# Attention's walk tables hold places in elements, with a table of its own for ScalarE, and both bucket tables lie in one tensor

## The chip, the cores and the metric

The kernel runs on one core of one Trainium2 chip. The metric is the device time of one launch in microseconds (us), the median of several runs. Engines are named as in the profile: PE is TensorE, DVE is VectorE, ACT is ScalarE, POOL is GpSimd (it issues the gathers and scatters with computed addresses), SP is SyncE (it issues the plain transfers).

## What is computed

A graph network of four layers on 6,250 nodes of 256 features and 100,000 edges. Each layer is applied to a normalised and rectified copy of `x` and added to it. Layers 0 and 2 are sums over neighbours with matrix products. Layers 1 and 3 are attention over the edges that end in each node:

```
# layer 1: 8 heads of 32, 8 relations; layer 3: 2 heads of 64
scores = leaky_relu(score_src[src] + score_dst[dst])
w      = exp(scores - segment_max(scores, dst)[dst])
out    = segment_sum(h[src] * w, dst) / segment_sum(w, dst)
```

## The kernel before

**Tiles, buckets, groups.** The edges are sorted on the chip by the node that they end in. Nodes are cut into NB = 49 buckets of 128. Each bucket's edges fill whole tiles of 128 edges, T = 832 tiles in all, padding included; the order of the tiles is data, not code. A table `tile_bucket`, one 32-bit number per tile, says which bucket a tile belongs to. Attention takes the tiles in NG = 52 groups of GA = 16. Its loop (`each_group`) is written out for CYCLE = 6 groups at a time and runs seven times, so groups 0 to 41 are in the loop; groups 42 to 51 are written out behind it with constant numbers. The function `attention` is built twice, as `l1a` (layer 1, 264 columns per edge row) and as `l3a` (layer 3, 130 columns).

**One group.** POOL gathers the rows of 16 tiles, one indirect DMA for each (L1081), into a ring of 3 groups (l1a) or 6 groups (l3a); in l1a it also scatters two pieces of another table (L1087). DVE computes scores, their running maxima over each node, and makes the 0/1 matrices `hot` and `hotT`; PE turns and spreads these (L1185 to L1206). ACT makes exponentials (`weigh`, L1109 and L1110), and DVE multiplies the gathered rows by them (`weigh_rows`, L1419). `shrink_first` (L1410) then scales what is left open from the group before. PE adds each tile into one of two open accumulators of `part` in PSUM (`sum_rows`, L1218). After every tile ACT runs `empty`: it copies a bank of `part` to a row of `sums` (L1126) and writes zeros into that bank (L1128). If the tile's bucket goes on in the next tile, that bank and that row are spare ones; else they are the real ones. PE waits before a tile until ACT has emptied as many tiles as that bucket needs (`emptied`).

**The order on each engine** is the order of the code; the engines meet only by semaphores. In one step of the loop, for group k, DVE runs scan, split and tops of group k+1, `make_scores(k + 2)`, which waits until group k+2 has landed, then `weigh_rows(k + 1)`, which waits for ACT's exponentials, and `shrink_first(k + 1)`. ACT runs in one step: four tiles of `empty`, the cast of `hot` (L1100), two tiles, two small copies, two tiles, `weigh(k + 1)`, eight tiles. POOL may gather a tile once PE has summed the tile whose place it takes.

**The table of the walk.** For each tile `order.walk` holds one number, `need * NEED + bank * BANK + from * EMPTY + to`, where `bank` is the accumulator that PE adds to (0 or 1), `from` the bank that ACT empties (0, 1, or 2 for the spare one) and `to` the row that it goes to. PE, ACT and DVE each load it to registers (`walk_of`) and take it apart in their own registers.
Of the kernel before, what the change touches and what calls it, by code (L numbers as in the profile page):

```python
# [15 lines left out]
NB = -(-N // P)  # L16
# [29 lines left out]
SHARE = 2  # L46
ASIDE = {"e0": 26, "s0p": 90, "s1p": 90, "l1x": 8, "l1f": 10, "n1": 32, "l1p": 300, "l1d": 38, "n2": 30, "l2p": 44, "l3f": 6, "l3w": 4}
BANKS = 2
EMPTY = 64
BANK = 256  # L50
NEED = 512
EPS = 1e-5
SCAT_HALVES = ((0, 6), (6, 11))
SG = 11
# [56 lines left out]
def sort_edges(nc, c, ends, t8_d, t11_d, alpha_d, rec_d, pads_d, todo_d, by_dst, by_src,  # L111
# [7 lines left out]
    with Box(nc, "so") as box:  # L119
# [60 lines left out]
        with nc.Block() as block:  # L180
# [78 lines left out]
            def _(dve):  # L259
# [93 lines left out]
                def tile_buckets(k, order):  # L353

                    dve.wait_ge(end_summed, k + 1)
                    nc.vector.tensor_copy(endT[:, :], ps_end[:, :])
                    nc.vector.tensor_copy(beforeT[:, :], ps_before[:, :])
                    dve.drain()
                    nc.vector.tensor_scalar(after[:, :], tile_no[:, :], endT[:, :], None, ALU.is_ge)
                    nc.vector.memset(order.tile_bucket[:, :], 0)  # L360
                    dve.drain().then_inc(after_ready, 1)
                    dve.wait_ge(bk_summed, k + 1)
                    nc.vector.tensor_scalar(order.ends[:, :], bucket_end[0:1, :], 1.0, None, ALU.add)
                    dve.drain()
                    nc.vector.memset(order.ends[:, NB - 1:NB], T + 1)
                    nc.vector.tensor_scalar(order.tile_bucket[:, 0:T // 2], ps_bk[0:1, :], float(NB - 1), None, ALU.min)
                    nc.vector.tensor_scalar(order.tile_bucket[:, T // 2:T], ps_bk2[0:1, :], float(NB - 1), None, ALU.min)
                    if order.follows is not None:
                        nc.vector.tensor_scalar(spread[:, 0:T // 2], ps_bk[:, :], float(NB - 1), None, ALU.min)
                        nc.vector.tensor_scalar(spread[:, T // 2:T], ps_bk2[:, :], float(NB - 1), None, ALU.min)  # L370
                        nc.vector.memset(order.follows[:, :, :], 0.0)
                        dve.drain()
                        for u in range(GA):
                            first = 1 if u == 0 else 0
                            nc.vector.tensor_tensor(order.follows[:, first:NG, u + 1],
                                                    spread[:, :].rearrange("p (g u) -> p g u", u=GA)[:, first:NG, u],
                                                    tile_before(spread, first, u), ALU.is_equal)
                        dve.drain()
                        nc.vector.tensor_scalar(order.follows[:, :, :], order.follows[:, :, :], 1.0, NEG, ALU.subtract, ALU.mult)
                        of = order.tile_bucket[:, 0:T]  # L380
                        goes_on, rest = after[0:1, :].bitcast(I32), spread[0:1, :].bitcast(I32)
                        nc.vector.memset(goes_on[:, T - 1:T], 0)
                        nc.vector.tensor_tensor(goes_on[:, 0:T - 1], of[:, 0:T - 1], of[:, 1:T], ALU.is_equal)
                        nc.vector.tensor_scalar(order.walk[:, :], of, BANKS - 1, None, ALU.bitwise_and)
                        dve.drain()
                        nc.vector.scalar_tensor_tensor(out=order.walk[:, :], in0=order.walk[:, :], scalar=float(EMPTY), in1=of,
                                                       op0=ALU.mult, op1=ALU.add)
                        dve.drain()
                        nc.vector.tensor_scalar(rest[:, :], order.walk[:, :], -1.0, float(EMPTY * BANKS + NB), ALU.mult, ALU.add)
                        dve.drain()  # L390
                        nc.vector.tensor_tensor(rest[:, :], rest[:, :], goes_on[:, :], ALU.mult)
                        dve.drain()
                        nc.vector.tensor_tensor(rest[:, :], order.walk[:, :], rest[:, :], ALU.add)
                        dve.drain()
                        nc.vector.tensor_scalar(order.walk[:, :], of, BANKS - 1, None, ALU.bitwise_and)
                        dve.drain()
                        nc.vector.scalar_tensor_tensor(out=rest[:, :], in0=order.walk[:, :], scalar=float(BANK), in1=rest[:, :],
                                                       op0=ALU.mult, op1=ALU.add)
                        dve.drain()
                        for at, need in ((0, ps_need), (T // 2, ps_need2)):  # L400
                            nc.vector.scalar_tensor_tensor(out=order.walk[:, at:at + T // 2], in0=need[:, :], scalar=float(NEED),
                                                           in1=rest[:, at:at + T // 2], op0=ALU.mult, op1=ALU.add)

                place(0, rec)
                for first, end in FRONTS:
# [529 lines left out]
    return table_of(nc, engine, order.walk, tile, n, (T + 1) * NEED - 1)  # L935

def scatter_part(c, box, n):
# [43 lines left out]
def attention(nc, tag, c, order, index, table, width, H, R, floor, near, sums, room, ring, breaks_d, later=None, shift=0):  # L982
# [8 lines left out]
    with Box(nc, tag) as box:  # L991
# [42 lines left out]
        with nc.Block() as block:  # L1034
# [59 lines left out]
            def _(act):  # L1094
# [22 lines left out]
                def within(value, high):  # L1117
                    return nc.s_assert_within(value, 0, high, skip_runtime_bounds_check_because="made within these bounds by the sort")

                def empty(k, u0, n):  # L1120
                    what = walk_of(nc, mybir.EngineType.Activation, order, k * GA + u0, n)
                    for u in range(n):
                        bank = flat(part[:, bass.ds(within((what[u] // EMPTY) % (BANK // EMPTY), BANKS), 1), 0:cols])
                        row = flat(sums[:, bass.ds(within(what[u] % EMPTY, NB), 1), 0:cols])
                        act.wait_ge(summed, k * GA + (ring * GA + u0 + u + 1))
                        nc.scalar.copy(row, bank)  # L1126
                        act.drain()
                        nc.scalar.copy(bank, c.zeros[:, 0:cols])  # L1128
                        act.drain().then_inc(emptied, 1)  # L1129
# [30 lines left out]
            def _(pe):  # L1160
# [49 lines left out]
                def sum_rows(g, j, tiles, walk, u0, also=None):  # L1210
                    k, slot = g * CYCLE + j, j % ring
                    for u in tiles:
                        if u == 0:
                            pe.wait_ge(eased, k + 1)
                        if u % Q == 0:
                            pe.wait_ge(messages, k * NQ + (u // Q + 1))
                        pe.wait_ge(emptied, (walk[u - u0] // NEED & 1023) + 1)
                        nc.tensor.matmul(flat(part[:, bass.ds((walk[u - u0] // BANK) % BANKS, 1), 0:cols]), hot[j % 3][:, u, :],  # L1218
                                         rows[:, slot * GA + u, :], start=False, stop=True,
                                         skip_group_check=True).then_inc(summed, 1)  # L1220
                        if also:
                            also(2 * u)
                            also(2 * u + 1)
# [43 lines left out]
            def _(dve):  # L1267
# [136 lines left out]
                def shrink_first(k):  # L1404
# [1 line left out]
                    hold(dve, emptied, (walk // NEED & 1023) + 1, held)  # L1406
                    dve.wait_ge(shrunk, k + 1)
                    dve.wait_ge(summed, k * GA + ring * GA)
                    a = flat(part[:, bass.ds((walk // BANK) % BANKS, 1), 0:cols]).rearrange("p (h c) -> p h c", h=H)
                    nc.vector.tensor_tensor(a, a, shrink[:, :].rearrange("p (h o) -> p h o", o=1).broadcast_to([P, H, C]), ALU.mult)  # L1410
                    dve.drain().then_inc(eased, 1)  # L1411

# [594 lines left out]
def build(nc, a, out_d):  # L2007
    c = Consts()
    c.x_d = nc.dram_tensor("x_parked", [NPAD, D], F32).ap()
    with Box(nc, "k") as top:  # L2010
        setup_constants(nc, top, c)
        by_dst, by_src = Order(), Order()
        for name, o in (("dst", by_dst), ("src", by_src)):
            o.tile_bucket = top.sb(f"bucket_{name}", [1, T + RING], I32)
            o.ends = top.sb(f"ends_{name}", [1, NB], I32)
            o.follows = None
        by_dst.local = top.sb("local", [P, T + G])
# [3 lines left out]
        by_dst.run_end = top.sb("run_end", [P, T])  # L2021
        by_dst.follows = top.sb("follows", [P, NG, GA + 1])
        by_dst.walk = top.sb("walk", [1, T], I32)
        c.rdeg = top.sb("rdeg", [P, NB])
        c.rdeg_made = False
        rec_dst_d = nc.dram_tensor("rec_dst", [P * T, 4], I32).ap()
# [57 lines left out]
```

## Time and profile before

| | |
|---|---|
| median of 3 runs | 9218.67 us (9218.57 to 9220.12) |
| the profiled execution, its own time | 9228.56 us |
| its span, first to last instruction | 9226.8 us |
| busy: POOL, PE, DVE, ACT | 69%, 51%, 44%, 20% of the span |
| `l1a` summing, first to last matmul of L1218 | 4224.9 to 5462.7 us |
| `l3a` summing, first to last matmul of L1218 | 8013.2 to 9083.4 us |

The two attention stages are 2.3 ms of the 9.2. The profile comes from one execution with its own time of 9228.56 us, 9.9 us above the median; differences that are read from it are laid on the median.

### The profile page before, as it was taken

To read this page: it belongs to the slowest core of one execution; us is meant where nothing else is said; L and a number is where in the kernel's file an instruction comes from. 1 tells how busy PE (TensorE), PEld (TensorE's weight loads), DVE (VectorE), ACT (ScalarE), POOL (GpSimd) and SP (SyncE) were. 2 spreads that over 40 slices of the span, in tenths; PEclk is the share of its full clock that TensorE was granted. 3 is DMA by queue.
4 is the path that set the end of the run, shared out by engine and by line. 5 is a ranking of instruction groups with operands and counts; after the bars stand their busy time and mean duration, and the time that the engine had idled before them with its cause. 6 is when DMAs were issued, how large, how long until landed. Compare 5 with 4: busy or idle time off the path is not lost. (4 is left out here: it accounts for less than half of the span.)

```text
span 9226.8 us, 124217 instructions
## 1 busy us (share of the span) xinstructions
PE 4722.0 (51%) x20884; PEld 3519.2 (38%) x20885; DVE 4089.5 (44%) x13681; ACT 1836.3 (20%) x5176; POOL 6381.2 (69%) x6566
## 2 busy tenths in 40 slices
PE   0000045554655556795666644555555555355565
PEld 0000034443544445343444423444444443345453
DVE  7785055555311113336777753222222222555554
ACT  0000000000100001214666642000000000355553
POOL 2777777776677775677777755777767776377770
PEclk9999987776877778897888876777777776555555
DMA  1001045555433333235444432333343334333332
GB/s 50 2 2 39 2 143 156 156 156 130 125 104 104 104 104 90 96 136 146 118 116 117 114 84 75 105 105 105 105 94 105 105 104 88 114 80 79 79 80 63
DMA packets 446894, 894.47 MB, mean 97 GB/s; under 512 B 148278, under 2 KB 265268, under 8 KB 439732
## 3 DMA queue, kind: packets, MB, share of 16 engines
q0 software_dynamic: 276352, 607.67, 25.9%
q1 hardware_dynamic: 170164, 282.83, 9.1%
q8 instruction: 108, 1.77, 0.1%
q14 instruction: 270, 2.21, 0.1%
HBM read 767.69 MB, written 108.83 MB: 95 GB/s over the span
## 5 line engine op out<-in xcount | busy, mean ns | idle before, releaser
L569 POOL DMA_INDIRECT g_rows<-h,g_idx x1664 | 1597.2, 960 | 546.4 <-issue 505.6
L627 PE MATMUL g_part<-g_rows,g_hot 128*128 128x257 f32 (+1 forms) x3328 | 1197.6, 537 | 888.8 <-DMA g_rows<-h,g_idx 880.6
L627 PEld LDWEIGHTS g_part<-g_rows,g_hot 128*128 128x128 f32 x3328 | 913.2, 281 | 1141.2 <-issue 939.5
L1081 POOL DMA_INDIRECT k_x<-l_rows,l3a_idx x832 | 798.6, 960 | 407.1 <-issue 236.7
L217 POOL DMA_INDIRECT rec_dst<-so_rec_ring,so_addr_ring x781 | 774.5, 992 | 385.4 <-issue 239.9
L1081 POOL DMA_INDIRECT k_x<-l_rows,l1a_idx x832 | 849.3, 1021 | 275.8 <-issue 230.6
L569 POOL DMA_INDIRECT l2r_rows<-support,l2r_idx x832 | 789.8, 949 | 277.6 <-issue 252.9
L569 POOL DMA_INDIRECT l2d_rows<-support,l2d_idx x832 | 789.9, 949 | 261.1 <-issue 252.6
L1218 PE MATMUL l1a_part<-k_x,l1a_hot 128*128 128x264 f32 x1664 | 633.9, 504 | 439.6 <-ACTq L1129 324.8
L627 PE MATMUL l2r_part<-l2r_rows,l2r_hot 128*128 128x256 f32 x1664 | 613.2, 548 | 450.4 <-DMA l2r_rows<-support,l2r_idx 447.6
L627 PE MATMUL l2d_part<-l2d_rows,l2d_hot 128*128 128x256 f32 x1664 | 602.9, 541 | 460.7 <-DMA l2d_rows<-support,l2d_idx 460.7
L1218 PE MATMUL l3a_part<-k_x,l3a_hot 128*128 128x130 f32 x1664 | 561.3, 488 | 374.0 <-DVEq L1411 225.9
L627 PEld LDWEIGHTS l2r_part<-l2r_rows,l2r_hot 128*128 128x128 f32 x1664 | 467.9, 288 | 595.7 <-issue 491.7
L627 PEld LDWEIGHTS l2d_part<-l2d_rows,l2d_hot 128*128 128x128 f32 x1664 | 460.9, 284 | 603.0 <-issue 502.3
L1218 PEld LDWEIGHTS l3a_part<-k_x,l3a_hot 128*128 128x128 f32 x1664 | 415.4, 310 | 434.9 <-issue 407.4
L1218 PEld LDWEIGHTS l1a_part<-k_x,l1a_hot 128*128 128x128 f32 x1664 | 308.0, 226 | 565.4 <-issue 549.9
L588 ACT COPY k_acc<-g_part 128x257 f32<-128x257 f32 (+1 forms) x98 | 36.6, 374 | 2066.6 <-PE g_part L627 2047.9
L1126 ACT COPY k_acc<-l1a_part x832 | 315.2, 379 | 401.1 <-issue 258.9
L644 DVE TENSOR_SCALAR g_idx<-k_rel_other 128x8 int32 (+1 forms) x104 | 19.4, 187 | 834.2 <-PE g_part L627 830.3
L644 DVE TENSOR_SCALAR l2r_idx<-l2s_other 128x8 int32 (+1 forms) x104 | 19.7, 189 | 776.9 <-PE l2r_part L627 774.8
L954 POOL DMA_INDIRECT rec_src<-l1p_records x300 | 287.7, 959 | 105.5 <-issue 96.4
L1744 PE MATMUL l1p_result<-l1t_wT,l1p_turned_sb 128*128 128x512 f32 x784 | 352.2, 603 | 14.3 <-DVE l1p_turned_sb L1758 14.3
(426 smaller groups left out, 8464.0 us busy)
## 6 DMA issues: line engine op xcount, KB each, us to landing
g_keyrow<-edge_keys SPq DMA_DIRECT2D x104, 512.0 KB, 4.1
l_rows<-l1p_out SPq DMA_DIRECT2D x49, 1056.0 KB
g_rows<-h,g_idx POOLq DMA_INDIRECT x1664, 2.8
l1a_local_row<-edge_locals SPq DMA_DIRECT2D x52, 512.0 KB
l3a_local_row<-edge_locals SPq DMA_DIRECT2D x52, 512.0 KB
k_x<-l_rows,l1a_idx POOLq DMA_INDIRECT x832
l2d_rows<-support,l2d_idx POOLq DMA_INDIRECT x832, 2.7
l2r_rows<-support,l2r_idx POOLq DMA_INDIRECT x832, 2.7
```

Of the source, the lines that this page charges most:

```text
L217: pool.indirect_dma_start(out=rec_d, out_offset=bass.IndirectOffsetOnAxis(ap=addr_ring[:, u:u + 1], axis=0), in_=rec_ring[:, u, :], in_off ...
L569: pool.indirect_dma_start(out=rows[:, j, u, 0:width], out_offset=None, in_=table, in_offset=bass.IndirectOffsetOnAxis(ap=idx[:, j, u:u + 1 ...
L588: nc.scalar.copy(acc[:, b, 0:cols], part[:, b % RUNS, 0:cols])
L627: nc.tensor.matmul(flat(part[:, bass.ds(buckets[u] % RUNS, 1), 0:cols]), hot[:, j, u, :], rows[:, j, u, 0:cols], start=False, stop=True, s ...
L644: nc.vector.tensor_scalar(idx[:, j, :], index[:, bass.ds(k * G, G)], shift, None, ALU.arith_shift_right).then_inc(staged, 1)
L954: pool.indirect_dma_start(out=c.rec_src_d, out_offset=bass.IndirectOffsetOnAxis(ap=part[:, u, 4:5], axis=0), in_=part[:, u, 0:4], in_offse ...
L1081: pool.indirect_dma_start(out=rows[:, slot * GA + u, :], out_offset=None, in_=table, in_offset=bass.IndirectOffsetOnAxis(ap=idx[:, j, u:u ...
L1126: nc.scalar.copy(row, bank)
L1218: nc.tensor.matmul(flat(part[:, bass.ds((walk[u - u0] // BANK) % BANKS, 1), 0:cols]), hot[j % 3][:, u, :], rows[:, slot * GA + u, :], star ...
L1744: last = nc.tensor.matmul(result[j][:, 0:n], turned_sb[:, u % 4, k * P:(k + 1) * P], w[:, k, :], start=(k == 0), stop=(k == 1))
```

## The change

The table is split. `order.walk`, read by PE and DVE, now holds `need * NEED + bank * 512`, with NEED = 2048: its remainder is the bank's place in elements, and `bank` is not multiplied out again. A new table `order.leave`, read by ACT alone, holds `from * 512 * FROM + to * 264`, with FROM = 16384: quotient and remainder are both places in elements. The sort makes both tables. `within`, which only states bounds, moves out of `attention`. The two `tile_bucket` tables, so far two tensors on partition 0, become partitions 0 and 32 of one tensor.

```
@@ the sort, on DVE
-nc.vector.tensor_scalar(order.tile_bucket[:, 0:T // 2], ps_bk[0:1, :], float(NB - 1), None, ALU.min)
+nc.vector.tensor_scalar(order.tile_bucket[:, 0:T // 2], ps_bk[order.lane:order.lane + 1, :], float(NB - 1), None, ALU.min)
...
 nc.vector.tensor_scalar(order.walk[:, :], of, BANKS - 1, None, ALU.bitwise_and)
+nc.vector.tensor_scalar(order.leave[:, :], of, float(ACCW), None, ALU.mult)
 dve.drain()
-nc.vector.scalar_tensor_tensor(out=order.walk[:, :], in0=order.walk[:, :], scalar=float(EMPTY), in1=of,
+nc.vector.tensor_scalar(whence[:, :], order.walk[:, :], float(WORDS), None, ALU.mult)
+dve.drain()
+nc.vector.scalar_tensor_tensor(out=order.leave[:, :], in0=whence[:, :], scalar=float(FROM), in1=order.leave[:, :],
                                op0=ALU.mult, op1=ALU.add)
...
@@ ACT, empty(k, u0, n)
-what = walk_of(nc, mybir.EngineType.Activation, order, k * GA + u0, n)
+what = leave_of(nc, mybir.EngineType.Activation, order, k * GA + u0, n)
 for u in range(n):
-    bank = flat(part[:, bass.ds(within((what[u] // EMPTY) % (BANK // EMPTY), BANKS), 1), 0:cols])
-    row = flat(sums[:, bass.ds(within(what[u] % EMPTY, NB), 1), 0:cols])
+    bank = flat(part)[:, bass.ds(within(nc, what[u] // FROM, BANKS * WORDS), cols)]
+    row = flat(sums)[:, bass.ds(within(nc, what[u] % FROM, NB * ACCW), cols)]
@@ PE, sum_rows
-nc.tensor.matmul(flat(part[:, bass.ds((walk[u - u0] // BANK) % BANKS, 1), 0:cols]), hot[j % 3][:, u, :],
+nc.tensor.matmul(flat(part)[:, bass.ds(within(nc, walk[u - u0] % NEED, (BANKS - 1) * WORDS), cols)], hot[j % 3][:, u, :],
@@ DVE, shrink_first
-a = flat(part[:, bass.ds((walk // BANK) % BANKS, 1), 0:cols]).rearrange("p (h c) -> p h c", h=H)
+a = flat(part)[:, bass.ds(within(nc, walk % NEED, (BANKS - 1) * WORDS), cols)].rearrange("p (h c) -> p h c", h=H)
@@ build
-    o.tile_bucket = top.sb(f"bucket_{name}", [1, T + RING], I32)
+tile_bucket = top.sb("bucket", [33, T + RING], I32)
+    o.tile_bucket = tile_bucket[o.lane:o.lane + 1, :]
+by_dst.leave = top.sb("leave", [1, T], I32)
```

```order
L921 TENSOR_LOAD k_walk
L1125 REGISTER_ALU
L1126 ISA x2
L1126 COPY k_acc<-l1a_part 128x264
L1128 COPY l1a_part<-k_zeros 128x264
```

and with the change:

```order
L920 TENSOR_LOAD k_leave
L1130 REGISTER_ALU
L1131 ISA
L1131 COPY k_acc<-l1a_part 128x264
L1133 COPY l1a_part<-k_zeros 128x264
```

One of the two ISA ahead of the copy is gone, at all 512 places in the program (loop bodies and written-out groups of both stages), that is in each of the 832 tiles of each stage. By the expressions in the code they held nine operations (a quotient, two remainders, four multiplications, two additions of a base); the one that stays holds six (a quotient, a remainder, two multiplications by the element's size, two additions). Behind the loop, in groups 42 to 51, the same places stand without REGISTER_ALU, since the number waited for is a constant; before:

```order
L1126 ISA x2
L1126 COPY k_acc<-l3a_part 128x130
L1128 COPY l3a_part<-k_zeros 128x130
```

On PE and DVE the number of instructions at L1218 and L1410 stays; each place's one ISA has three operations where it had five. DVE in the sort, where the tables are made (`so_spread` and `so_after` are borrowed rows), stands before and now as follows:

```order
-L386 SCALAR_TENSOR_TENSOR k_walk<-k_walk,k_bucket_dst 1x832
-L389 TENSOR_SCALAR so_spread<-k_walk 1x832
-L391 TENSOR_TENSOR so_spread<-so_spread,so_after 1x832
-L393 ISA so_spread<-k_walk,so_spread 1x1664
-L395 TENSOR_SCALAR k_walk<-k_bucket_dst 1x832
-L397 SCALAR_TENSOR_TENSOR so_spread<-k_walk,so_spread 1x832
+L385 TENSOR_SCALAR k_leave<-k_bucket 1x832
+L387 TENSOR_SCALAR so_spread<-k_walk 1x832
+L389 SCALAR_TENSOR_TENSOR k_leave<-so_spread,k_leave 1x832
+L392 TENSOR_SCALAR k_walk<-k_leave 1x832
+L395 TENSOR_TENSOR k_walk<-k_walk,so_after 1x832
+L397 ISA k_leave<-k_leave,k_walk 1x1664
```

The same number of instructions, with one SCALAR_TENSOR_TENSOR fewer and one TENSOR_SCALAR more.

## Rows read from the trace of the kernel before

**Rows 1.** Stretches: us; PE, PEld, DVE, ACT, POOL busy; PEclk; DMA share; GB/s

```profile
4226.00:5248.00 1022.00, 649.01 (x4830) 443.95 (x4829) 743.03 (x1437) 631.47 (x1554) 780.81 (x765) 0.82 0.43 117
8014.00:8907.00 893.00, 525.82 (x3475) 449.08 (x3476) 498.47 (x2000) 467.56 (x1554) 677.59 (x708) 0.53 0.32 79
```

**Rows 2.** ACT's copies in the second stretch: busy us, mean ns, idle before

```profile
L1126 ACT COPY k_acc<-l3a_part x672 | 180.0, 268 | 344.6 <-issue 232.3 <-PE l3a_part L1218 112.4
```

**Rows 3.** POOL: gathers' min/median/max ns, first and last start; l1a's groups

```profile
L1081 POOL DMA_INDIRECT k_x<-l_rows,l1a_idx x832: 941/947/1997, 4158.7 to 5419.1; - x167
L1081 POOL DMA_INDIRECT k_x<-l_rows,l3a_idx x832: 940/945/1466, 7959.0 to 9009.8; - x167
...
L1081 POOL DMA_INDIRECT k_x<-l_rows,l1a_idx x832 | 849.3, 1021 | 275.8 <-issue 230.6 <-PE l1a_part L1218 31.0 <-DVE l1a_idx L1282 14.3
L1087 POOL DMA_INDIRECT rec_src<-l1a_todo x104 | 110.2, 1059 | 42.9 <-issue 29.9 <-DMA l1a_todo<-todo 11.5 <-PE l1a_part L1218 1.5
```

**Rows 4.** Waits: l1a's and l3a's POOL, then PE and DVE in l3a's loop

```profile
POOL k_x L1081 <- PE l1a_part L1218: 31.0, 76, 2.0
...
POOL k_x L1081 <- PE l3a_part L1218: 16.2, 53, 0.3
...
PE l3a_part L1218 <- DVEq L1411: 217.0, 37, 6.8
...
DVE k_x L1419 <- ACT k_x L1110: 231.3, 42, 6.7
```

**Rows 5.** ACT in order of time, a loop group of l3a, and the loop's turn

```profile
8451.57 0.27 ACT L1126 COPY k_acc<-l3a_part  x1 [0.69 <-issue]
8451.91 0.27 ACT L1128 COPY l3a_part<-k_zeros 128x130 f32 x1
8452.64 0.27 ACT L1126 COPY k_acc<-l3a_part  x1 [0.46 <-issue]
...
8525.50 0.27 ACT L1126 COPY k_acc<-l3a_part  x1 [3.62 <-issue]
```

**Rows 6.** ACT in order of time, groups 42 to 51 of l3a

```profile
9014.73 0.27 ACT L1126 COPY k_acc<-l3a_part  x1 [0.55 <-issue]
...
9015.73 0.27 ACT L1126 COPY k_acc<-l3a_part  x1 [0.39 <-issue]
...
9079.98 0.27 ACT L1126 COPY k_acc<-l3a_part  x1 [0.73 <-issue]
...
9097.24 0.27 ACT L1128 COPY l3a_part<-k_zeros 128x130 f32 x1
```

**Rows 7.** POOL, then DVE, in order of time, one moment of l1a

```profile
4708.23 1.97 POOL L1081 DMA_INDIRECT k_x<-l_rows,l1a_idx  x1 [0.31 <-issue]
...
4708.15 1.23 DVE L1292 TENSOR_TENSOR l1a_hot<-k_iota,k_local 128x1024 f32<-128x1024 f32 x1 [0.20 <-issue]
```

**Rows 8.** End of l1a: DVE, then ACT, in order of time

```profile
5428.21 0.39 DVE L1326 TENSOR_TENSOR l1a_score<-l1a_picked,k_x 128x128 f32<-128x128 f32 x1 [4.22 <-DMA k_x<-l_rows,l1a_idx]
...
5436.19 0.38 ACT L1126 COPY k_acc<-l1a_part  x1 [3.68 <-PE l1a_part L1218]
...
5478.35 0.38 ACT L1128 COPY l1a_part<-k_zeros 128x264 f32 x1
```

**Rows 9.** End of l3a: two stretches (columns as in rows 1), then DVE, PE

```profile
9020.00:9025.00 5.00, 3.74 (x34) 3.14 (x33) 3.98 (x22) 2.44 (x10) 0.00 (x0) 0.50 0.75 141
9025.00:9035.00 10.00, 6.31 (x40) 5.24 (x38) 3.33 (x10) 6.28 (x19) 0.00 (x0) 0.50 0.01 3
...
9071.02 2.48 DVE L1419 TENSOR_TENSOR k_x<-k_x,l3a_ps_top 128x512 f32<-128x512 f32 x4 [7.77 <-ACT k_x L1110]
...
9074.45 4.55 PE L1218 MATMUL l3a_part<-k_x,l3a_hot 128*128 128x130 f32 x16 [6.37 <-ACTq L1129]
```

**Rows 10.** DVE's groups in the sort, two of the table's instructions

```profile
L397 DVE SCALAR_TENSOR_TENSOR so_spread<-k_walk,so_spread 1x832 int32<-1x832 int32 x1 | 1.0, 1014 | 0.1
L395 DVE TENSOR_SCALAR k_walk<-k_bucket_dst 1x832 int32<-1x832 int32 x1 | 0.6, 581 | 0.1
```

More of the change, by code:

```diff
@@ L48 @@
 BANKS = 2
-EMPTY = 64
-BANK = 256
-NEED = 512
+WORDS = 512
+NEED = 4 * WORDS
+FROM = 1 << 14
 EPS = 1e-5
@@ L365, in tile_buckets @@
                     nc.vector.memset(order.ends[:, NB - 1:NB], T + 1)
-                    nc.vector.tensor_scalar(order.tile_bucket[:, 0:T // 2], ps_bk[0:1, :], float(NB - 1), None, ALU.min)
-                    nc.vector.tensor_scalar(order.tile_bucket[:, T // 2:T], ps_bk2[0:1, :], float(NB - 1), None, ALU.min)
+                    nc.vector.tensor_scalar(order.tile_bucket[:, 0:T // 2], ps_bk[order.lane:order.lane + 1, :], float(NB - 1), None, ALU.min)
+                    nc.vector.tensor_scalar(order.tile_bucket[:, T // 2:T], ps_bk2[order.lane:order.lane + 1, :], float(NB - 1), None, ALU.min)
                     if order.follows is not None:
@@ L380, in tile_buckets @@
                         of = order.tile_bucket[:, 0:T]
-                        goes_on, rest = after[0:1, :].bitcast(I32), spread[0:1, :].bitcast(I32)
+                        goes_on, whence = after[0:1, :].bitcast(I32), spread[0:1, :].bitcast(I32)
                         nc.vector.memset(goes_on[:, T - 1:T], 0)
@@ L384, in tile_buckets @@
                         nc.vector.tensor_scalar(order.walk[:, :], of, BANKS - 1, None, ALU.bitwise_and)
+                        nc.vector.tensor_scalar(order.leave[:, :], of, float(ACCW), None, ALU.mult)
                         dve.drain()
-                        nc.vector.scalar_tensor_tensor(out=order.walk[:, :], in0=order.walk[:, :], scalar=float(EMPTY), in1=of,
+                        nc.vector.tensor_scalar(whence[:, :], order.walk[:, :], float(WORDS), None, ALU.mult)
+                        dve.drain()
+                        nc.vector.scalar_tensor_tensor(out=order.leave[:, :], in0=whence[:, :], scalar=float(FROM), in1=order.leave[:, :],
                                                        op0=ALU.mult, op1=ALU.add)
                         dve.drain()
-                        nc.vector.tensor_scalar(rest[:, :], order.walk[:, :], -1.0, float(EMPTY * BANKS + NB), ALU.mult, ALU.add)
+                        nc.vector.tensor_scalar(order.walk[:, :], order.leave[:, :], -1.0, float(BANKS * WORDS * FROM + NB * ACCW),
+                                                ALU.mult, ALU.add)
                         dve.drain()
-                        nc.vector.tensor_tensor(rest[:, :], rest[:, :], goes_on[:, :], ALU.mult)
+                        nc.vector.tensor_tensor(order.walk[:, :], order.walk[:, :], goes_on[:, :], ALU.mult)
                         dve.drain()
[L393 to L398, printed above, removed]
+                        nc.vector.tensor_tensor(order.leave[:, :], order.leave[:, :], order.walk[:, :], ALU.add)
                         dve.drain()
@@ L401, in tile_buckets @@
                             nc.vector.scalar_tensor_tensor(out=order.walk[:, at:at + T // 2], in0=need[:, :], scalar=float(NEED),
-                                                           in1=rest[:, at:at + T // 2], op0=ALU.mult, op1=ALU.add)
+                                                           in1=whence[:, at:at + T // 2], op0=ALU.mult, op1=ALU.add)
                 place(0, rec)
@@ L935, in walk_of, with within, leave_of @@
     return table_of(nc, engine, order.walk, tile, n, (T + 1) * NEED - 1)
+def within(nc, value, high):
+    return nc.s_assert_within(value, 0, high, skip_runtime_bounds_check_because="made within these bounds by the sort")
+def leave_of(nc, engine, order, tile, n):
+    return table_of(nc, engine, order.leave, tile, n, BANKS * WORDS * FROM + NB * ACCW)
 def scatter_part(c, box, n):
@@ L1115, in fade @@
                     nc.scalar.activation(shrink[:, :], fall[:, :], ACT.Exp).then_inc(shrunk, 1)
-                def within(value, high):
-                    return nc.s_assert_within(value, 0, high, skip_runtime_bounds_check_because="made within these bounds by the sort")
                 def empty(k, u0, n):
-                    what = walk_of(nc, mybir.EngineType.Activation, order, k * GA + u0, n)
+                    what = leave_of(nc, mybir.EngineType.Activation, order, k * GA + u0, n)
                     for u in range(n):
-                        bank = flat(part[:, bass.ds(within((what[u] // EMPTY) % (BANK // EMPTY), BANKS), 1), 0:cols])
-                        row = flat(sums[:, bass.ds(within(what[u] % EMPTY, NB), 1), 0:cols])
+                        bank = flat(part)[:, bass.ds(within(nc, what[u] // FROM, BANKS * WORDS), cols)]
+                        row = flat(sums)[:, bass.ds(within(nc, what[u] % FROM, NB * ACCW), cols)]
                         act.wait_ge(summed, k * GA + (ring * GA + u0 + u + 1))
@@ L2012, in build @@
         by_dst, by_src = Order(), Order()
-        for name, o in (("dst", by_dst), ("src", by_src)):
-            o.tile_bucket = top.sb(f"bucket_{name}", [1, T + RING], I32)
+        tile_bucket = top.sb("bucket", [33, T + RING], I32)
+        for name, o, o.lane in (("dst", by_dst, 0), ("src", by_src, 32)):
+            o.tile_bucket = tile_bucket[o.lane:o.lane + 1, :]
             o.ends = top.sb(f"ends_{name}", [1, NB], I32)
```

## The prediction

> **What bounds the kernel now.** The page's first part makes POOL the busiest engine, 69% of the span. That is a mean over stages, so I went to the two stages that read the table of the walk and asked each engine for its own pace: how many us it takes for a group of 16 tiles. The view of POOL's line gives the first and last of its 832 gathers [rows 3]: in l3a (9009.8 - 7959.0) / 831 x 16 = 20.23 us a group. In l1a 1260.4 us for the same count; take off one start-up wait of 11.5 us and the waits for PE, below, and 23.9 remain (two scatters a group are in it). A gather lasts 947 ns and has a gap of 0.30 us before it whether it waits or not, so of the 31.0 us that l1a's gathers "waited" for PE in 76 places [rows 4] 76 x 0.305 = 23.2 are this gap, and 7.8 us are real; in l3a 16.2 - 53 x 0.305 = 0.
>
> ACT's pace in the loop: the stretches of rows 1 reach from ACT's first copy of group 0 to its first of group 42, 42 groups each, in l3a 672 copies [rows 1, 2]: l1a 1022 / 42 = 24.33 us, l3a 893 / 42 = 21.26 us. That is slower than POOL in both. That ACT makes this pace itself, and isn't kept waiting, is what the rows in order of time show: copy, 0.07 us, zeros, 0.46 us, copy, mostly called "issue", where its sequencer takes registers apart [rows 5]. In l3a 210 of its copies are put down to PE with 112.4 us, a mean of 0.53, 0.07 over the gap that is there anyway. So ACT is busy 467.56 of 893 us and yet full. The others wait for it: DVE 231.3 us for the exponentials, which stand on ACT behind eight emptied tiles, and PE for what DVE does with them, 217.0 us [rows 4].
>
> What follows from the two paces in l3a: each loop group PE and ACT fall 21.26 - 20.23 = 1.03 us further behind the gathers, 43 us over 42 groups. The ring of six groups takes that up, so POOL doesn't feel it. In groups 42 to 51, without REGISTER_ALU, ACT needs (9079.98 - 8907) / 9 = 19.2 us and makes up 9 x 1.03 = 9. So l3a ends 34 us later than POOL's pace asks for. In l1a the ring is three groups; there ACT's lag comes back to POOL as the 7.8 us.
>
> **The change on ACT.** It removes one of two ISA per tile. Its price is in no row alone, so bounds. Below: REGISTER_ALU, one addition, costs 0.46 - 0.39 = 0.07 us, since the gap without it is 0.39 [rows 5, 6]. The same for a lone ISA of three operations: behind the exponentials the gap holds a table load too, 0.69 in the loop, where the load's place is worked out by such an ISA, and 0.55 behind it, without; (0.69 - 0.46) - (0.55 - 0.39) = 0.07. Above: the two ISA are 0.39 less 0.07 for the drain, 0.32 us, or 0.16 each. By operations it is three of nine, 0.107. One of the three is a remainder, which may well be dearer than a multiplication. I take 0.11 us, 1.8 us a group.
>
> The Trainium skill gives 50 ns for a sequencer's dispatch ("DMA: Bandwidth & Descriptors", Anatomy of one DMA); it speaks of a DMA's instruction, and the addition's 0.07 here is a little more. By 50 ns ACT would make 20.46 us a group in l3a, fall 10 us behind in the loop and make that up behind it: nearly the same sum.
>
> **l3a.** ACT's pace becomes 21.26 - 1.76 = 19.5, under POOL's 20.23. The engines behind the gathers then wait for rows, not for ACT. The lag doesn't grow, and 34 us go. Checked from the end: the last gather is issued at 9010.8, but the DMA engines are still 75% busy to 9025 and 1% after it [rows 9], so the last rows land at about 9025. Then scores 0.7, the four products 2.5, `shrink_first` and PE's start 0.8: PE sums group 50 from 9029. ACT follows it by 1 us, 16 tiles at 1.00 - 0.11 and 2 us of small work: 9046. Group 51 took ACT from 9079.98 to 9097.51, 17.5 us [rows 6]; now 15.8: 9062. Before it was 9097.5, so 35 us. DVE and PE could keep this: DVE is busy 498 of 893 us and PE 526 [rows 1], 11.9 and 12.5 us a group. I put 35. Price if the cover is thinner: every 0.1 us a group by which anything stays above 20.23 is 4 us.
>
> **l1a.** ACT goes to 24.33 - 1.76 = 22.6, under POOL's 23.9; POOL's 7.8 us of waits go. The end: DVE waits until 5428.2 for the last rows, ACT has caught up with PE at 5436.19, and then empties 32 tiles to 5478.73 [rows 8]: 32 x 0.11 = 3.5 us. Together 11.
>
> **PE, DVE, the sort.** Two operations fewer in PE's ISA lie under its waits for DVE and ACT, 217 us in l3a's loop; without that cover they would be worth at most 832 x 0.11 us a stage. DVE's are 52 a stage, beside the same waits. In the sort, where DVE is alone on the path, one instruction of 1.01 us becomes one of 0.58 [rows 10], and a drain goes: 0.5 us won. The merged bucket tensor is read by the same loads, the table of the walk for ACT by as many as before: nothing. No DMA is added or moved.
>
> **Sum:** 35 + 11 + 0.5 = 46.5 us of the profiled execution's 9228.6, and of the median: 9218.7 - 46.5 = 9172.
>
> **Rivals.**
>
> *POOL's gathers get longer, or shorter.* Once POOL sets the pace in both stages, what slows a gather is on the path. A row shows what does: one took 1.97 us while DVE ran `l1a_hot`, an operation with two inputs in SBUF [rows 7]. The mean in l1a is 1021 ns against a median of 947 [rows 3]: 832 x 0.074 = 62 us in the stage. DVE's step will lie at a fixed phase to the gathers, since it waits for their landing. If both `l1a_hot` of each group always hit one, at 1.0 us each, that is 104 us, 42 more than now, and the change comes to 9214, no change. If none hits, 62 us go as well: 9110. The Trainium skill has the rule ("SBUF — State Buffer", Who interferes with whom): a DVE instruction with two SBUF inputs holds back a GpSimd instruction that reads SBUF. The trace agrees, but not on when. More hits: 8%; clearly fewer, over 20 us: 11%.
>
> *The instruction isn't what costs.* If the 0.32 us are the quotient and remainders, 0.1 each, and instruction and multiplications nearly free, a remainder's 0.1 still goes. But if registers are worked out while the copy before runs, little goes. At 0.02 us a tile l3a still falls 30 us behind and makes up 12, so it wins 16; l1a, 24.0 against 23.9, wins 5: 9198. The gap's 0.07 for a bare addition speaks against it. 9%, half of it within 0.2%.
>
> *ACT becomes slower.* `leave` holds numbers up to 16.8 million, where `walk` held up to 426 thousand, and both are divided at run time. If a quotient takes longer the larger the number or the divisor is, the six operations may cost more than the nine. It decides from 0 on: 0.05 us more a tile are 0.8 us a group on the engine that sets both paces, 83 us over 104 groups: 9300. No row has two quotients of different size, so nothing speaks for it but that it can't be excluded. 5%.
>
> *More is saved.* At 0.16 us a tile nothing more comes from the loops, which POOL holds; the ends give 3 us. Beyond that PE's clock, 0.53 of full in l3a [rows 1], might be granted higher when PE waits differently; the products behind l3a run at it. 3%.
>
> **Numbers.** The forecast, -30 to -62 us, has 64%; its own range is 9157 to 9189. Gathers clearly faster, or more saved: 14%, down to 9110. Little saved or more hits: 17%, 9190 to 9215. Slower: 5%. The range for 8 in 10 is 9135 to 9200. 0.2% of 9219 is 18 us, about what a measurement of this kernel can tell from none. Faster by more than that: 64 + 14 + half of the 17, 86%; within it 9%; slower 5%.
>
> **What the changed profile would show.** Right: the gap before ACT's copy falls from 0.46 to about 0.35, and from 0.39 to 0.28 behind the loop. POOL's l3a gathers still run over 1051 us. DVE's wait for the exponentials falls from 5.5 us a group to about 2, and a wait for landed rows takes its place. From the last gather's start to the last zeros: l3a 52 us instead of 87; l1a 56 instead of 59; l1a's POOL shows no real wait for PE. Wrong, if the gap stays at 0.44 or more; if ACT's loop pace in l3a stays above 20.3; if l1a's gathers have a mean far from 1021 ns.

## The result, and the profile after

| | before | changed |
|---|---|---|
| median us | 9218.67 (9218.57 to 9223.27, 5 runs) | 9171.16 (9166.35 to 9173.25, 5 runs) |
| ratio, 95% interval | | 0.9943 (0.9932 to 0.9955) |

The change makes the kernel 47.5 us faster by the medians; 9172 was forecast. (The ratio is an estimate of its own and not the quotient of the two medians, which is 0.9948.) The page of the changed kernel, its span and its first part:

```profile
span 9169.4 us, 122552 instructions
PE 4696.4 (51%) x20884; PEld 3512.5 (38%) x20885; DVE 4084.8 (45%) x13681; ACT 1836.3 (20%) x5176; POOL 6374.9 (70%) x6566
```

ACT's busy time has not changed at all: it was and is 1836.3 us. What has changed is time that the page calls idle. POOL's line of the gathers, then who waited for them (us, times):

```profile
L1089 POOL DMA_INDIRECT k_x<-l_rows,l1a_idx x832: 942/946/1997, 4158.3 to 5407.0; - x167
L1089 POOL DMA_INDIRECT k_x<-l_rows,l3a_idx x832: 939/944/1463, 7939.0 to 8990.4; - x167
...
  PE l3a_part L1223: 14.9, 49
...
  PE l1a_part L1223: 10.4, 34
who waited for it (us, times):
  DVE l3a_score L1333: 249.7, 49
  DVE l1a_score L1331: 38.1, 21
```

Beside [rows 3]: in l3a POOL's 832 gathers take 1051.4 us from first to last start, as before (1050.8), and in l1a 1248.7 instead of 1260.4. Its "waits" for PE in l1a are 34 of 0.305 us, the gap that it has anyway, where they held 7.8 us of real waiting [rows 4]. DVE now waits for landed rows, 49 times in l3a.

ACT in order of time, a loop group of l3a and a place behind the loop (start, us, engine, line, operation, idle before):

```profile
8410.08 0.27 ACT L1131 COPY k_acc<-l3a_part  x1 [0.34 <-issue]
8410.41 0.27 ACT L1133 COPY l3a_part<-k_zeros 128x130 f32 x1
...
8964.94 0.27 ACT L1131 COPY k_acc<-l3a_part  x1 [0.27 <-issue]
...
9041.53 0.27 ACT L1131 COPY k_acc<-l3a_part  x1 [0.27 <-issue]
9041.87 0.27 ACT L1133 COPY l3a_part<-k_zeros 128x130 f32 x1
```

The gap was 0.46 in the loop and 0.39 behind it [rows 5, 6]. The last zeros end at 9042.1 instead of 9097.5. DVE's waits in l3a (us, times, longest):

```profile
DVE l3a_score L1333 <- DMA k_x<-l_rows,l3a_idx: 249.7, 49, 13.8
...
DVE k_x L1424 <- ACT k_x L1118: 5.0, 3, 2.9
```

In the loop DVE had waited 231.3 us for the exponentials [rows 4]; over all of l3a 5.0 are left. That the rows come last now is shown by who is waited for.

The two spans, piece by piece (us, from the same two lines and the zeros' last end):

| piece | before | after | difference |
|---|---|---|---|
| start to l1a's first gather (the sort is in it) | 4158.7 | 4158.3 | -0.4 |
| l1a, first to last gather's start | 1260.4 | 1248.7 | -11.7 |
| l1a, from there to the last zeros | 59.6 | 56.1 | -3.5 |
| to l3a's first gather | 2480.3 | 2475.9 | -4.4 |
| l3a, first to last gather's start | 1050.8 | 1051.4 | +0.6 |
| l3a, from there to the last zeros | 87.7 | 51.7 | -36.0 |
| to the end | 129.3 | 127.3 | -2.0 |

That is 57.4 of two profiled executions, of which the one of before lay 9.9 above its median: 47.5 of the medians. The attention stages hold 50.6 of it, all but 7.

### The profile page after: what moved, and what is told of

It reads as the page before. It is cut to its first block and busy times, and to the rows that moved or that the text cites. A ratio compares the mean times of both kernels' runs of the same rounds, so it can differ in the third digit from the quotient of the medians.

```text
span 9169.4 us, 122552 instructions
## 1 busy us (share of the span) xinstructions
PE 4696.4 (51%) x20884; PEld 3512.5 (38%) x20885; DVE 4084.8 (45%) x13681; ACT 1836.3 (20%) x5176; POOL 6374.9 (70%) x6566
## 5 line engine op out<-in xcount | busy, mean ns | idle before, releaser
L1089 POOL DMA_INDIRECT k_x<-l_rows,l1a_idx x832 | 844.0, 1014 | 267.8 <-issue 242.5
L1223 PE MATMUL l1a_part<-k_x,l1a_hot 128*128 128x264 f32 x1664 | 607.0, 488 | 406.2 <-ACTq L1134 238.2
L1223 PE MATMUL l3a_part<-k_x,l3a_hot 128*128 128x130 f32 x1664 | 530.4, 474 | 235.7 <-ACTq L1134 116.2
L1749 PE MATMUL l1p_result<-l1t_wT,l1p_turned_sb 128*128 128x512 f32 x784 | 352.3, 603 | 14.2 <-DVE l1p_turned_sb L1763 14.2
```

The lines of the kernel that those rows point to most:

```text
L1089: pool.indirect_dma_start(out=rows[:, slot * GA + u, :], out_offset=None, in_=table, in_offset=bass.IndirectOffsetOnAxis(ap=idx[:, j, u:u ...
L1223: nc.tensor.matmul(flat(part)[:, bass.ds(within(nc, walk[u - u0] % NEED, (BANKS - 1) * WORDS), cols)], hot[j % 3][:, u, :], rows[:, slot * ...
L1749: last = nc.tensor.matmul(result[j][:, 0:n], turned_sb[:, u % 4, k * P:(k + 1) * P], w[:, k, :], start=(k == 0), stop=(k == 1))
```

## The experiments

Each was timed beside the kernel before on the same chip. Its median was 9223.21 beside e1 to e4, 9219.59 beside e5, e7, e9 and e10, and 9219.15 beside e6 and e8; so times from different sets compare to a few us only, and each ratio is against the kernel before of its own set.
```profile
L1126 ACTq FUSED_REGOPS  x3328: 46/112/201, 4226.2 to 9096.8; - x196
```

```profile
L1131 ACTq FUSED_REGOPS  x1664: 131/139/182, 4225.2 to 9041.4; - x185
```

```profile
L1131 ACTq FUSED_REGOPS  x1664: 131/139/182, 4224.9 to 9044.7; - x185
```

```profile
L1131 ACTq FUSED_REGOPS  x3328: 46/112/201, 4225.4 to 9075.8; - x196
```

```profile
L1132 ACTq FUSED_REGOPS  x3328: 46/118/213, 4220.5 to 9085.8; - x196
```

```profile
L1131 ACTq FUSED_REGOPS  x1664: 155/163/214, 4222.5 to 9060.4; - x185
L1131 ACTq ALU_OP  x1664: 35/35/35, 4222.8 to 9060.6; - x185
```

```profile
L1126 ACTq FUSED_REGOPS  x3328: 118/152/198, 4224.1 to 9189.3; - x196
```

```profile
L1135 ACTq FUSED_REGOPS  x1664: 55/55/65, 4222.3 to 9069.0; - x185
```

Where a tile has two of them, the median in such a row mixes the two; taken apart tile by tile the trace gives the durations in this table (ns; the gap is the commonest one ahead of ACT's copy in l3a's loop):

| kernel | sequencer's instructions | their sum | gap | gap less sum | median us |
|---|---|---|---|---|---|
| e5 | 55 | 55 | 253 | 198 | 9199.08 |
| changed, e1 | 139 | 139 | 337 | 198 | 9171.16, 9170.29 |
| e3 | 163 + 35 | 198 | 424 | 226 | 9190.93 |
| e2 | 173 + 46 | 219 | 444 | 225 | 9204.95 |
| before | 186 + 46 | 232 | 456 | 224 | 9218.67 |
| e9 | 186 + 46 | 232 | 456 | 224 | 9215.54 |
| e4 | 168 + 123 | 291 | 515 | 224 | 9320.26 |

The gap is the instructions' own durations plus 198 ns, and 26 to 28 more for a second instruction, below called 27. The Trainium skill ("Perfetto Trace Analysis", Per-instruction lifecycle) says that the profile shows of a sequencer's instruction only its execution, not fetch, decode and the push behind it; the 27 ns agree with that.

**e1_act_only.** The change on ACT and in the sort; PE and DVE keep their five operations.

```
-flat(part)[:, bass.ds(within(nc, walk[u - u0] % NEED, (BANKS - 1) * WORDS), cols)]
+flat(part[:, bass.ds((walk[u - u0] // WORDS) % BANKS, 1), 0:cols])
```

> The change's part on ACT alone: ACT reads the new table, PE and DVE take the walk's number apart with five operations, as before. My theory (ACT's sequencer sets the pace of both attention stages): all of the gain, 9171 us, and the gap before ACT's copy is 0.34 us in the loop, as with the whole change. Rival (PE's shorter expression is what brings it): 9219, no change. Half and half: 9195.

9170.29 us, ratio 0.9942 (0.9929 to 0.9956) against the change's 0.9943. The whole gain is ACT's; the edits on PE and DVE bring nothing that can be measured.

**e2_pe_dve_only.** The table of its own stays, but holds `from * 64 + to`, and ACT takes it apart in nine operations again, in two instructions.

```
+bank = flat(part[:, bass.ds(within(nc, (what[u] // EMPTY) % 4, BANKS), 1), 0:cols])
+row = flat(sums[:, bass.ds(within(nc, what[u] % EMPTY, NB), 1), 0:cols])
```

> The change's part on PE and DVE alone, and the merged bucket tensor: ACT still has two ISA of nine operations per tile, from a table of its own that holds numbers under 200. My theory: no gain, 9219, and a gap of 0.46 us before ACT's copy. Rival (PE's expression, or the layout of the tensors): 9171. It also tells whether the size of the number divided matters: were small numbers quicker to divide, the gap would be under 0.46.

9204.95, ratio 0.998 (0.9971 to 0.9989): 18.3 us faster than the kernel before, where none was expected. The first instruction takes 173 ns, not 186. The numbers in its table are small (under 200), those of before up to 426 thousand.

**e9_large_numbers.** e2 with 409,600 added to every number of ACT's table; the code that takes it apart is the same, and the remainders drop what was added.

```
+LIFT = 1600 * 256
-nc.vector.tensor_scalar(order.leave[:, :], of, 1.0, None, ALU.mult)
+nc.vector.tensor_scalar(order.leave[:, :], of, 1.0, float(LIFT), ALU.mult, ALU.add)
```

> The change's part on PE and DVE alone, as before, but each number that ACT takes apart is 409,600 larger, which changes no place (it is a multiple of 256): same nine operations, numbers as large as the walk's were. That part alone ran 18 us faster than the kernel before with a gap of 0.444 for 0.456 us. If that came from the small numbers: gap back at 0.456, time 9219. If it came from PE's shorter expression or the layout: gap 0.444, time 9205.

9215.54, ratio 0.9995 (0.9986 to 1.0004), and the instruction is back at 186 ns. So a quotient or remainder does take longer for a larger number: 13 ns a tile here. e9 is 10.6 us slower than e2 by the medians, and 14.2 when each is taken against its own kernel before. What is left of e9's gain, 4 us, can't be told from none, so PE's shorter expression and the layout bring nothing that can be measured. The trace of the kernel before has the same effect in it: `need`, and with it the number, grows from tile to tile, and the first instruction commonly takes 173 ns in tiles 2 to 31, 178 in tiles 32 to 80 and 186 from tile 81 on, in both stages alike.

**e3_seven_ops.** The change with one superfluous remainder on ACT. It no longer fits in one instruction: a FUSED_REGOPS of six and a bare ALU_OP.

```
-bank = flat(part)[:, bass.ds(within(nc, what[u] // FROM, BANKS * WORDS), cols)]
+bank = flat(part)[:, bass.ds(within(nc, (what[u] // FROM) % (4 * WORDS), BANKS * WORDS), cols)]
```

> The whole change, but with a seventh operation (a remainder that changes nothing) in ACT's expression; it stands in a second instruction. If an instruction costs 0.07 us and what it does little: gap 0.41. If operations cost, 0.04 each, and instructions nothing: 0.38. In both ACT's pace in l3a comes to 20.0 to 20.5 us a group against POOL's 20.23, so the time stays within a few us of the whole change: 9171 to 9178. Rival (time goes in proportion to ACT's instruction time, no bound by POOL): 0.07 us is 58% of the 0.12 saved, so 58% of the gain is lost, 9199.

9190.93, ratio 0.9965 (0.9951 to 0.9978): between the two forecasts. The gap grows by 87 ns, 59 of execution and 28 for being two, to 0.424 us, where 0.38 or 0.41 was expected; so ACT stays above POOL's pace, which the expectation had excluded. ACT's pace in l3a's loop is 20.91 us a group, 0.68 over POOL's 20.23, so it falls 42 x 0.68 = 28.6 us behind and makes some of it up behind the loop; the stretch from the last gather's start to the last zeros is 70.1 us, where the change has 51.7. The difference, 18.4, is nearly all of the 20 us that this kernel loses beside e1, the change on ACT timed in the same set. This is the prediction's arithmetic of paces at a second point.

**e4_more_ops.** The kernel before with two superfluous remainders of powers of two.

```
+bank ... within(((what[u] // EMPTY) % (2 * BANK // EMPTY)) % (BANK // EMPTY), BANKS)
+row ... within((what[u] % (2 * EMPTY)) % EMPTY, NB)
```

> The kernel before with two remainders more (that change nothing) in ACT's two ISA per tile: eleven operations in the same two instructions. Theory of the instruction's price: gap 0.46 to 0.48, time 9219 to 9250. Theory of the operation's price, 0.04 each: gap 0.54 us, and as ACT sets both paces above POOL's there is nothing to soften it: 0.08 x 16 x 104 groups = 133 us more, 9352.

9320.26, ratio 1.0105 (1.009 to 1.012). The gap grows by 59 ns, 30 for each remainder, and 1664 x 0.059 = 98 us is what the kernel loses, 97 (9223.21 in its set). Above the old gap every ns a tile costs in full, in both stages: ACT's pace is 25.29 and 22.29 us a group, and POOL's gathers wait for PE,

```profile
POOL k_x L1081 <- PE l1a_part L1218: 77.0, 94, 3.7
POOL k_x L1081 <- PE l3a_part L1218: 42.1, 68, 5.5
```

77.0 - 94 x 0.305 = 48 us of real waiting in l1a, and in l3a 21, where before there was none: its ring of six groups is full.

**e5_two_tables.** Quotient and remainder go too: `from` and `to` lie in two tables, each number used as it is. ACT loads both.

```
-what = leave_of(nc, mybir.EngineType.Activation, order, k * GA + u0, n)
+to, at = leave_of(nc, mybir.EngineType.Activation, order, k * GA + u0, n)
-bank = flat(part)[:, bass.ds(within(nc, what[u] // FROM, BANKS * WORDS), cols)]
-row = flat(sums)[:, bass.ds(within(nc, what[u] % FROM, NB * ACCW), cols)]
+bank = flat(part)[:, bass.ds(within(nc, at[u], BANKS * WORDS), cols)]
+row = flat(sums)[:, bass.ds(within(nc, to[u], NB * ACCW), cols)]
```

> The whole change, and ACT reads the two places from two tables (the second on partition 64 of the bucket tensor), so that its one ISA per tile has four operations and no quotient or remainder; each load is followed by a second one, five more in a group. Theory (POOL sets the pace, ACT has slack): the gap falls to about 0.28 us and the time hardly moves, 9165 to 9173. Rival (ACT still sets the pace, or the time is proportional to its instruction time): half as much again as the change won, about 9150.

9199.08, ratio 0.9978 (0.9969 to 0.9987): 28 us slower than the change, not equal to it. The gap is the shortest of all, 253 ns, but ACT's loads of the tables, first of the changed kernel and then of e5, are

```profile
L920 ACTq TENSOR_LOAD <-k_leave x416: 308/497/573, 4217.8 to 9034.3; - x139
```

```profile
L924 ACTq TENSOR_LOAD <-k_leave x416: 328/672/769, 4214.9 to 9061.9; - x139
L924 ACTq TENSOR_LOAD <-k_bucket x416: 480/670/733, 4215.3 to 9062.6; - x139
```

416 loads are four a group in each stage, and e5 has two for each. In the order of time in l3a's loop the four places took 0.31, 0.50, 0.50 and 0.55 us; they now take twice 0.48, 0.67, 0.67 and 0.73, one load behind the other. One of the four lies under the cast of `hot` (1.90 us) and costs nothing. What the other three add comes out of two kernels whose pace ACT sets: 20.88 us a group in e5 and 21.26 before, though the gaps alone give back 16 x 0.203 = 3.2 us; the loads have taken 2.9 of it. Against the change the gaps give back only 16 x 0.084 = 1.3. So ACT's pace is 20.88 in l3a and 24.44 in l1a (21.26 and 24.33 before), above POOL's again in both. The expectation named the second loads and put no price on them. Why the first load of a pair is longer too was not tried.

The next two ask whether POOL is the bound now, as the prediction says, and was not before.

**e7_hot_by_tile.** The change with `l1a_hot` made by 832 TENSOR_SCALAR of 128x128, as `l3a_hot` is, instead of 104 TENSOR_TENSOR with two inputs in SBUF.

```
-if R == 1:
+if True:
```

> The whole change, and in l1a DVE makes the 0/1 matrices by sixteen TENSOR_SCALAR of one SBUF input each, as l3a does, in place of two TENSOR_TENSOR of two SBUF inputs. DVE's work grows by about 0.8 us a group. Theory (POOL sets l1a's pace, and what lengthens its gathers is on the path): the gathers' mean falls from 1014 to about 970 ns and the time by 30 to 40 us, to 9131 to 9141. Rival (l1a isn't paced by POOL): gathers shorter, time 9171. Second rival (TENSOR_SCALAR holds gathers up as well): gathers stay at 1014 ns, time 9171.

**e10_before_hot.** The same edit in the kernel before.

> The kernel before, with that same edit of DVE alone. Theory (before, ACT set l1a's pace, 24.33 us a group against POOL's 23.9, so shorter gathers had nothing to bring but the end of a wait): gathers as much shorter as in the changed kernel, but the time falls by 5 to 10 us at most, 9209 to 9215. Rival (POOL was the bound already and ACT's lag a shadow of it): 30 to 40 us faster here too, 9180 to 9190.

l1a's groups of gathers, first e7's, then e10's (busy us, mean ns, idle before and what ended it):

```profile
L1089 POOL DMA_INDIRECT k_x<-l_rows,l1a_idx x832 | 812.1, 976 | 279.8 <-issue 233.0 <-PE l1a_part L1223 31.5 <-DVE l1a_idx L1287 15.0
```

```profile
L1081 POOL DMA_INDIRECT k_x<-l_rows,l1a_idx x832 | 817.0, 982 | 303.1 <-issue 229.9 <-PE l1a_part L1218 58.7 <-DVE l1a_idx L1282 14.5
```

The gathers get shorter by nearly the same in both, 31.9 us from the changed kernel's 844.0 and 32.3 from 849.3 [rows 3]. With the change 28.7 us of it are gained (9142.49, ratio 0.9917, 0.9903 to 0.993); without it nothing that can be told from none (9214.06, ratio 0.9995, 0.9986 to 1.0004): POOL's waits for PE, 58.7 us in 83 places, are 33 us of real waiting where they were 7.8, so 26 of the 32 are given back to the wait for ACT. The bound was the chain through ACT, and is POOL. The longest gather falls from 1997 to 1417 ns; e7's line:

```profile
L1089 POOL DMA_INDIRECT k_x<-l_rows,l1a_idx x832: 942/946/1417, 4153.4 to 5375.3; - x167
```

Laid beside DVE's operations in time, no gather that overlaps `l1a_hot` in e7 takes more than 1107 ns; the 1417 ns and the others over 1200 stand beside other operations, most of them `l1a_picked`. That ties the gathers of up to 1997 ns to that one DVE operation. The edit changes its number of inputs in SBUF and the length of each operation together, so which of the two does it is not told apart.

**e6_spread_pads.** The edges that pad a tile all name row 0 of the gathered table. Here those of one tile each name another row; they have no weight, so the sums are the same.

```
+pool.iota(spread[:, :].bitcast(I32), pattern=[[7, T]], base=0, channel_multiplier=3).then_inc(iota_made, 1)
 nc.vector.memset(pads[:, :, 1:2], -1)
+dve.wait_ge(iota_made, 3)
+nc.vector.tensor_copy(pads[:, :, 0], spread[:, :].bitcast(I32))
```

> The whole change, and the padding slots, which all named node 0, name nodes spread over the table (7 x tile + 3 x partition); they still add nothing. It tests the step of my sum that l3a's end is held by the last rows' landing, 13 us after the last gather is issued and 8 us in l1a, against 1.7 in the middle. If rows of one address are what is slow: those landings come to about 2 us, the DMA engines' share there falls from 0.9 to about 0.35, l3a's and l1a's ends come 6 us earlier each, and the four gather stages, whose PE trails the last gather by 18 to 21 us for 8 to 11 in the middle, win about 8 each: 9120 to 9135. Rival (the last rows land late for another reason, such as nothing queued behind them): 9171.

9103.22, ratio 0.9875 (0.986 to 0.989), 68 us below the change and more than I expected. Two stretches at the end of l3a's gathers, of the changed kernel, whose last gather starts at 8990.4, and then of e6, where it starts at 8932.1 (columns as in [rows 1]); the second of each lies 7 to 12 us behind it:

```profile
8980.00:8990.00 10.00, 6.97 (x62) 6.14 (x63) 8.03 (x37) 4.74 (x12) 7.56 (x9) 0.50 0.84 37
...
8997.00:9002.00 5.00, 0.00 (x0) 0.00 (x0) 0.00 (x0) 2.16 (x8) 0.00 (x0) 0.59 0.88 42
```

```profile
8914.00:8924.00 10.00, 4.23 (x34) 3.44 (x34) 8.26 (x32) 4.04 (x15) 7.56 (x9) 0.58 0.23 55
...
8939.00:8944.00 5.00, 4.64 (x31) 3.77 (x31) 2.69 (x16) 2.16 (x8) 0.00 (x0) 0.50 0.00 0
```

The last tiles are padding, so 128 descriptors ask for one and the same row. The DMA engines are then 84% busy for 37 GB/s; with spread rows 23% for 55 GB/s, a fifth of the time for a byte. The last packets end 13.6 us after the last gather's start in the changed kernel and 2.1 in e6. From the last gather's start to the last zeros it is 51.7 us with the change and 40.3 in e6. All six stages of gathers in the kernel end on such tiles: from l2d's last gather to l2r's first 25.2 us became 13.3, from l2r's last to l3a's first 152.9 became 142.5. By stage, from the last gather to what follows it, e6 wins 13.0, 11.3, 6.7 (l1a), 11.9, 10.4 and 11.4 us, 65 of the 68. In l1a the last packets ended 8.8 us behind the last gather and now end 4.3 behind it, so there was less to win. The expectation had all six stages, at 6 and 8 us each: the size was too small, not the count.

**e8_pads_hot.** e6 and e7 together.

> Spread padding and the matrices by tile in l1a together, on the whole change. The edits act at different places (the ends of stages, l1a's gathers), so the gains add: the time is that of the spread padding alone less 29 us, about 9095 to 9105. Rival (both shorten the same end of l1a): some 5 us less than the sum.

9082.38, ratio 0.9851 (0.9837 to 0.9864), the best of the kernels here, 136.8 us under the kernel before. e7's edit adds 20.8 to e6, less than its 28.7 alone. Yet l1a itself gains as much: from its first gather to its last zeros 1273.1 us for e6's 1299.6, 26.5 less, where e7 has 1280.3 for the change's 1304.8, 24.5 less. The missing 8 us lie where the edit changes nothing: up to l1a's first gather e7 is 4.9 us shorter than the change and e8 2.2 longer than e6, and in l3a e8 is 3.7 longer than e6. Pieces of equal code differ by so much between executions: up to l1a's first gather the kernel before and e10 are the same code, and took 4158.7 and 4152.8 us. So e8 does not show that the two edits take from each other. Which engine holds l1a in e8 is open: ACT's pace is 23.58 us a group and POOL's 23.54, POOL's 62 waits for PE (31.3 us) hold 12 us of real waiting, and from 4226 to 5226 us ACT itself waits for PE 147.0 us in 285 places, 51 more than its gap of 0.337 there.

## Why the prediction was right

**ACT's sequencer sets the pace of both stages.** Right: e1 has all of the gain, e4 makes the kernel slower by just what it adds, and e7 beside e10 shows the bound of l1a pass from ACT to POOL. The prediction showed only for l3a that ACT is hardly kept waiting. In l1a's loop ACT was less full; its waits for PE in the kernel before, 4226 to 5248 us (us, times, longest):

```profile
ACT k_acc L1126 <- PE l1a_part L1218: 112.1, 185, 7.4
```

Less the gap of 0.45 each, 29 us are real waiting, 0.7 a group. That ACT's register work is on the path there too rests on e4 and e10.

**The price, 0.11 us a tile, bounds 0.07 to 0.16.** Measured 0.119. But the prediction says "its price is in no row alone", and that was wrong: the view of the source line prints 3328 FUSED_REGOPS of 46 to 201 ns. The second of two takes 46 ns and costs 27 beside that, 73 in all, at the lower bound that was drawn from the bare addition. The other 46 or so of the 119 are the operations: 186 ns became 139. With e5, quotient and remainder together are 139 - 55 = 84 ns; the four other operations and the instruction's start are the 55.

**l3a, 35 us.** Right: 35.4 from first gather to last zeros. Each step shows: loop pace 20.02 us a group on ACT, no longer above POOL's 20.24; gathers over 1051 us; 51.7 us behind the last gather's start, for 52 forecast. The lag of PE's first sum behind a group's first gather stays at 47 us through the loop, where it grew to 92. That DVE would still wait 2 us a group for exponentials was too cautious; it waits 5.0 us in all.

**l1a, 11 us.** The term was mis-sized: 15.2. The end gave 3.5, as forecast. The gathers gave 11.7 for 7.8: the real waits went as forecast (34 waits are left, all the usual gap), and the gathers themselves were 5.3 us shorter in this execution (844.0 for 849.3 us busy), the scatters 2.5 us longer. In e1 the mean gather was 1021 ns, as before, and the stretch was 1249.4 us all the same, with scatters that were 2 us shorter; so these few us belong to one execution and not to the change.

**Sort, 0.5; PE and DVE, nothing.** The piece up to l1a's first gather is 0.4 shorter, which is no proof: e10, with the code of the kernel before up to there, took 5.9 us less for it. e1 shows nothing for PE and DVE.

**The sum, 46.5 us.** The pieces that it is made of measure 35.4 + 15.2 + 0.4 = 51.0 in the two profiled executions, one of which was 9.9 us over its median; the medians differ by 47.5, and e1's by 52.9 in its own set. The mechanism and its size are right, but a forecast within 1 us is luck at this spread.

**Rivals.** *Gathers longer or shorter* did not come with the change (1014 against 1021 ns), but e7 shows that the mechanism is real and on the path now. *The instruction isn't what costs*: part of it is (73 of 119 ns). e3, which brings the second instruction back, loses 20 us. *ACT slower for large numbers*: the effect exists, 13 ns from numbers under 200 to 400 thousand (e2, e9), a quarter of what it would have needed to make 0.05 us, and one instruction fewer outweighs it. Above 0.4 million the changed kernel's own trace tells it: 25 tiles, as many as there are even buckets, are those with `from` 0 and numbers up to 12,672, all others have 8.4 to 16.8 million. At the places in the code where 139 ns is usual the former take 131. So up to 16.8 million nothing worse came.

**Where the gain ends.** In l3a ACT meets POOL's pace when its group is 1.03 us shorter, 64 ns a tile, a gap of 392 ns. The change's 337 is past it, so about half of the saving a tile has nothing to show for it in the loop. By that reckoning e5's shorter instruction could not have gained much even with a free load; no run shows it.

## What to carry to other kernels

An engine that is busy 20% of the span can set the pace through its sequencer; look at the pace of each engine per unit of work, and at its sequencer's rows, before its busy share. Numbers that address instructions by registers are best stored as the final place, in one table: where the engine that reads them sets the pace, a quotient, a remainder and a second instruction each cost on every tile, and a second load at every place where nothing covers it. Once such a bound is lifted, ask what holds the next one: here the rows that padding gathers, and one DVE operation that lengthens the gathers.

## What was not expected of the hardware

- A register instruction's duration depends on the value divided: the same code took 173 ns on numbers under 200 (e2) and 186 on numbers of 409,600 and more (e9).
- Where ACT makes two loads to registers in a row (e5), each commonly takes 0.67 us where a single one took 0.50.
- Gathers in which all 128 descriptors name one row kept the DMA engines 84% busy at 37 GB/s, beside 23% at 55 GB/s with spread rows.
- One `l1a_hot` with two inputs in SBUF takes a gather beside it from 0.95 to as much as 2.0 us; as TENSOR_SCALAR with one (e7), to at most 1.11. The Trainium skill ("SBUF — State Buffer", Who interferes with whom) says that a DVE instruction with two inputs in SBUF contends with a GpSimd instruction that reads SBUF, and the trace agrees. The same section says that `tensor_tensor` was not seen to stall a DMA; the gathers of up to 1997 ns here differ from that, and the measurement decides.
